# Two-layer conditioned transformer on one core: the first layer's division of heads 0 to 7 moves behind a set of maxima, its projection ahead of a set of scores

**Profile.** One profiled execution on the slowest core, in us unless ns is written; L12 is line 12 of the kernel. 1 busy time (PEld: TensorE's weight loads), 2 busy tenths in 40 slices (PEclk: granted clock), 3 DMA queues, 4 the chain that ended last, 5 costly groups with the idle time before them and its releaser, 6 DMA issues.

```text
span 929.4 us, 16907 instructions
## 1 busy us (share of the span) xinstructions
PE 835.3 (90%) x6288; PEld 651.4 (70%) x6288; DVE 581.3 (63%) x1360; ACT 459.8 (49%) x1238; POOL 143.6 (15%) x153
## 2 busy tenths in 40 slices
PE   5746789999999887979989999999999999999997
PEld 1334557777677765757877788788787877887775
DVE  4775686867868564766664666566665675664710
ACT  2335456445463354445443745647457447465421
POOL 1221222223221120001000101011111010110111
PEclk9768799999999999889999999999999999999999
DMA  8240000000000000000011001001000010010000
GB/s 302 92 187 1 13 1 2 18 18 2 19 1 18 19 1 18 1 1 19 1 46 48 22 2 35 1 1 35 1 27 9 2 35 1 1 35 1 17 19 34
DMA packets 12543, 25.70 MB, mean 28 GB/s; under 512 B 2040, under 2 KB 7184, under 8 KB 11952
## 3 DMA queue, kind: packets, MB, share of 16 engines
q1 hardware_dynamic: 12464, 24.63, 7.7%
HBM read 22.46 MB, written 2.16 MB: 26 GB/s over the span
## 4 chain that ended last, share of the span: by engine, by line
PE 72%; DVE 16%; issue 5%; ACT 5%; SPq 1%; DMA 1%; POOL 0%; DVEq 0%; POOLq 0%; ACTq 0%
PE T L484 10%; PE T L341 9%; PE V L446 6%; PE T L364 6%; PE R L467 6%; PE T L353 6%; PE R L501 6%; PE T L383 5%; DVE nm L1082 4%; PE T L320 3%; PE T L492 2%; PE T L394 2%; PE R L432 2%; ACT pt L843 2%; PE R L484 2%
## 5 line engine op out<-in xcount | busy, mean ns | idle before, releaser
L853 ACT ACTIVATE pt<-T,negb 128x256 f32<-128x256 f32 x256 | 117.8, 475 | 57.2 <-DVE negb L1091 57.1
L484 PE MATMUL T<-h,ffn 128*128 128x256 f32 x576 | 134.3, 385 | 2.2 <-ACT pt L853 1.8
L1113 DVE TENSOR_TENSOR qk<-T,qk 128x512 fp32r<-128x512 f32 x64 | 44.3, 691 | 128.0 <-ACT qk L819 128.0
L484 PEld LDWEIGHTS T<-h,ffn 128*128 128x128 f32 x576 | 108.2, 192 | 18.4 <-issue 3.1
L341 PE MATMUL T<-hx,w_high 128*128 128x256 f32 x512 | 107.3, 293 | 4.1 <-issue 2.2
L1082 DVE TENSOR_REDUCE nm<-T 128x2 f32<-128x512 f32 x128 | 79.2, 680 | 46.0 <-PE T L394 45.8
L865 ACT COPY osb<-V 128x256 f32<-128x256 f32 x64 | 23.9, 373 | 160.8 <-PE V L446 160.4
L843 ACT ACTIVATE pt<-T 128x512 f32<-128x512 f32 x128 | 66.1, 603 | 66.8 <-PE T L417 66.8
L1100 DVE TENSOR_SCALAR pt<-pt,rinv 128x256 f32<-128x256 f32 x256 | 94.6, 432 | 2.2
L1088 DVE TENSOR_REDUCE negm<-T 128x2 f32<-128x512 f32 x128 | 82.0, 681 | 16.5 <-PE T L353 16.5
L341 PEld LDWEIGHTS T<-hx,w_high 128*128 128x128 f32 x512 | 83.7, 190 | 4.6 <-issue 4.4
(11 more groups left out here) (145 smaller groups left out, 1439.3 us busy)
## 6 DMA issues: line engine op xcount, KB each, us to landing
g<-gates SPq DMA_DIRECT2D x24, 256.0 KB, 3.4
w_raw<-in_W_qkv SPq DMA_DIRECT2D x1, 3072.0 KB, 10.0
X<-in_x SPq DMA_DIRECT2D x8, 256.0 KB, 10.3
ffn<-in_W SPq DMA_DIRECT2D x2, 1024.0 KB, 6.2
out<-X SPq DMA_DIRECT2D x8, 256.0 KB, 2.5
w_raw<-in_adaT SPq DMA_DIRECT2D x2, 768.0 KB, 5.5
w_raw<-in_W_mod SPq DMA_DIRECT2D x2, 768.0 KB, 8.4
wo<-in_W_out SPq DMA_DIRECT2D x1, 1024.0 KB, 12.1
```

The costliest lines, as they stand in the source:

```text
L484: ins = mm(bank[:, j * NTOK:(j + 1) * NTOK], ws[:, k, c:c + P], h2[:, k, :], start=(k == 0), stop=(k == FT - 1))
L853: ins = a.activation(weight(n, 2 * u + hh)[:, c], bank[:, c], ACT.Exp, bias=negb[:, u % 2, hh, t:t + 1], scale=SCALE[1], accum_out=rsum[:, ...
```

**Old kernel.**

| quantity | value |
|---|---|
| time, median of 3 runs | 930.23 us (929.85 to 930.46) |
| profiled execution, its own time | 931.21 us |
| its span | 929.4 us |
| TensorE matmul busy | 835.3 us (90%) |
| VectorE busy | 581.3 us (63%) |
| ScalarE busy | 459.8 us (49%) |
| GpSimd busy | 143.6 us (15%) |
| chain that ended last, whole span | TensorE 72%, VectorE 16%, issue 5%, ScalarE 5% |
| the same from 60 to 420 us, largest lines | L484 11.8%, VectorE maxima L1082 9.3%, issue 8.7% |
| mean granted TensorE clock | 0.962 of full speed |

**Reference program.**

```python
def _L0_cond_ref(x, c, positions, norm1_w, qkv_w, q_norm_w, k_norm_w, proj_w, proj_b, norm2_w, w1, w3, w2, ada_w, ada_b):
    B, N, C = x.shape                                   # 8, 256, 256
    H, D = (HEADS, HEAD_DIM)                            # 16, 16
    mod = (c @ ada_w.T + ada_b)[:, None, :]
    sh_msa, sc_msa, g_msa, sh_mlp, sc_mlp, g_mlp = jnp.split(mod, 6, axis=-1)
    h = modulate(rmsnorm(x, norm1_w), sh_msa, sc_msa)
    qkv = (h @ qkv_w.T).reshape(B, N, 3, H, D)
    q, k, v = (qkv[:, :, 0], qkv[:, :, 1], qkv[:, :, 2])
    q = rmsnorm(q, q_norm_w)
    k = rmsnorm(k, k_norm_w)
    q_r, k_r = apply_rope3d(q[..., :ROPE_DIM], k[..., :ROPE_DIM], positions)
    q = jnp.concatenate([q_r, q[..., ROPE_DIM:]], axis=-1)
    k = jnp.concatenate([k_r, k[..., ROPE_DIM:]], axis=-1)
    attn = jnp.einsum('bnhd,bmhd->bhnm', q, k) * D ** (-0.5)
    attn = jax.nn.softmax(attn, axis=-1)
    o = jnp.einsum('bhnm,bmhd->bnhd', attn, v).reshape(B, N, C)
    x = x + g_msa * (o @ proj_w.T + proj_b)
    h2 = modulate(rmsnorm(x, norm2_w), sh_mlp, sc_mlp)
    ff = jax.nn.silu(h2 @ w1.T) * (h2 @ w3.T) @ w2.T
    return x + g_mlp * ff

# layer 1, with 16 heads of 64, layer norms and biases:
# x = x + g_msa * (attention(modulate(layernorm(x))) @ W_out + b_out)
# x = x + g_mlp * (gelu(modulate(layernorm(x)) @ W1 + b1) @ W2 + b2)
```

**Modification.** Three blocks move; no operation is added, removed or altered. On VectorE, `normalise(n, 0)` moves from the end of step 6 to step 7, behind that step's maxima. On TensorE, `project_first(n - 1)` in step 3 moves ahead of the scores of that step, and so takes its bank before them. On VectorE, the product that reads that bank, `gate_projected(n - 1)`, moves ahead of the maxima of step 3.

```diff
--- TensorE
                     for m in first(n):
                         if u % 2 == 0:
                             scores_T(m, u // 2)
+                    if u == 3:
+                        for m in first(b):
+                            project_first(m)
                     for m, v in unit_at(n, u + 5):
                         for m in first(m):
                             if u % 2:
                                 scores(m, v // 2)
...
                     if u == 3:
-                        for m in first(b):
-                            project_first(m)
                         for m in coming(n):
                             turned("xnT", m, xn, xn_ok)
--- VectorE
                         for m in second(m):
                             unit_heads(m, w)
+                    if u == 3:
+                        for m in first(b):
+                            gate_projected(m)
                     for m, w in unit_at(n, u + 5):
                         for m in first(m):
                             if u % 2:
                                 maxima(m, w)
                                 maxima(m, w + 1)
...
                     if u == 3:
-                        for m in first(b):
-                            gate_projected(m)
                         for m in first(d):
                             swiglu(m, 2)
...
                         for m in first(d):
                             gate_down(m)
+                    if u == 7:
                         for m in first(n):
                             normalise(m, 0)
-                    if u == 7:
                         for m in first(f):
                             scale_heads(m, 0)
                         for m in first(b):
                             swiglu(m, 0)
```

**Effect.** The kernel now needs 0.54% less time.

The changed kernel took 926.64 us (median of 22 runs, 921.9 to 928.5) against 930.2 us (median of 22 runs, 928.37 to 932.71). The ratio is 0.9946, with a 95% interval of 0.9933 to 0.996: faster by 0.4 to 0.67%, which is 3.7 to 6.2 us.

What follows compares the result with a forecast made beforehand. The prediction took TensorE as busy almost throughout a full turn of layer 0, so only its stops, mainly for VectorE, could shrink. Its terms, 2.8 + 2 - 1 + 1 = 4.8 us saved, gave 925.4 us, between 921.0 and 929.3.

Steps and rivals of the forecast that it cites:

- Of 1.39 us I keep about 0.13 per turn: Full turns of layer 0, stop ahead of the transposed scores: division behind the maxima moves most of the wait, saving 0.13 us.
- The projection fills that gap: about 0.42 us per turn: Step 3 of full turns: the ready projection, issued first, fills the 0.44 us stop ahead of the scores, saving about 0.42 us.
- There nearly the whole 1.85 us counts, about 2 with what follows: Start of the second turn, 7.25 us stop ahead of the scores: earlier maxima save nearly 1.85 us, about 2 in all.
- Maxima up to 1.99 us later cost about 1 us: Step 3 of the second turn, with no feed-forward to fill: maxima up to 1.99 us later cost about 1 us.
- The last turns of layer 0 give about 1: Last turns of layer 0: a gain of about 1 us.
- The way to the other side: Every full turn: late step 3 maxima hold the next matmuls about 1 us, about 933 us; slower by over 0.2%: chance 0.09.

**Why the prediction was right, and where its terms were off.**

The forecast was 925.4 us, between 921.0 and 929.3; measured were 926.64 us, and by the ratio 925.2 (0.9946 x 930.2). The direction and the mechanism, stops of TensorE that shrink where VectorE held its banks, held. That the size came so near is in part luck, as the paragraph on the granted clock says. Turn n is the one with the softmax of sequence n: turn 1 is the second turn of the forecast, and turn 7 has the last softmax of layer 0.

**The main cause.** The larger part of the gain is the division's, at the two ends of layer 0, where TensorE waited for the maxima behind it. With the division moved alone the kernel took 0.9965 of the time before (0.9951 to 0.9978), about 3.3 us of the 5.0 that the whole change gave (0.9946). At the start of turn 1 the stop for the maxima fell from 7.25 to 5.41 us, because the division no longer stands ahead of them; in turn 7 two stops for maxima, of 1.12 and 0.39 us, went. The projection issued first fills a stop in every full turn: three full turns took 114.91 us in place of 116.72, 0.60 us each, at full granted clock in both, and 1.4 of these 1.81 us are idle time of TensorE. How much of this reached the time of the whole kernel is not resolved: the interval of the whole change (0.9933 to 0.996) and that of the division alone overlap, and the projection moved alone was slower (1.0041) or, with turn 1 in the old order, no faster (1.0001). That the clock alone is not the gain was shown by filling the stop ahead of turn 1 with matmuls, whose results are overwritten, in the old order: the stretch from the first matmul of turn 1 to its query and key projection fell from 18.21 to 15.77 us, and the time stayed (1.0002), because TensorE then waited 3.86 us for VectorE at the next turn.

**"Of 1.39 us I keep about 0.13 per turn"** (the division behind the maxima, in a full turn): right in kind, smaller in size. With the division moved alone a full turn was 0.04 to 0.07 us shorter. The stop moved, as forecast, to the scores one step on (0.99 to 1.33 us), which need the bank that the SwiGLU product frees. Putting the division behind that product as well took that stop away, shortened the full turn by a further 0.75 to 0.78 us, and gave 0.9903 of the time before; 0.24 to 0.61 us came back as a wait for the following maxima.

**"The projection fills that gap: about 0.42 us per turn"** (the stop of 0.44 us ahead of the scores of step 3): it gave 0.55 to 0.57, read from the full turns of the kernel with the projection moved alone. The stop was longer than the 0.44 us in the profile's bracket: from the start of the matmuls ahead of it to the next matmul it took 2.40 us with the stop and 1.80 without, so it was 0.60 us by the starts. The condition that the gating product frees its bank in time was needed: with that product behind the maxima TensorE stopped for 2.72 us in step 3 and the kernel took 947.85 us.

**"There nearly the whole 1.85 us counts, about 2 with what follows"** (the division, at the start of turn 1): the stop fell by 1.84 us. With the division moved alone, turn 1's query and key projection started 3.36 us earlier, of which 0.91 stood ahead of the change, so 2.45.

**"Maxima up to 1.99 us later cost about 1 us"** (behind the early projection in turn 1): 1.49 us at about the same clock (17.32 against 15.83 us from the turn's first matmul to its query and key projection, each with the stop ahead of turn 1 filled; the division's place differs between them too), and 0.68 us without the filling (18.27 against 17.59, the second with the division moved alone). So the term itself was fair; the wait behind the late maxima was 1.52 to 1.53 us. What it lacks is the clock, which can fall behind that wait: with the projection moved alone the query and key projection behind it took 4.98 us in place of 3.70. In all turns the projection alone was slower than before (1.0041), and without turn 1 equal to it (1.0001).

**"The last turns of layer 0 give about 1"**: in the profiled pair the stretch from turn 5's query and key projection to turn 7 gave 1.75 us and the one from there to layer 1's first projection 1.15, of which the full turns' share of the first is about 0.6. So this term was nearer 2 there. With the division moved alone the first gave 1.24 us and the second lost 0.93.

**What the sum left out** is the granted clock. In the profiled pair the span fell by 8.7 us, but 7.1 us of this is busy time of TensorE, for the same matmuls, at a mean granted clock of 0.971 against 0.962; what the stops alone gave can't be read from that pair. Of the 22 executions, twelve ran at 0.962 to 0.964, the clock of the profiled execution before; their median of 927.4 us is 2.8 us under the kernel before. The ten at 0.971 to 0.972 have a median of 922.6 us, 7.6 us under it. No execution took 925.4 us: the forecast of 4.8 us lies between the two groups, and how near the median comes to it depends on how many executions fall into each. The clock is likely also why the parts do not add up: the projection moved from turn 2 on, without the division, gave 0.55 to 0.57 us per full turn, and about 2 us were lost again from turn 7 to layer 1 (134.01 us against 131.66), with TensorE busy 1.9 us longer for the same matmuls; with the division moved too, that stretch took 131.48 us.

**The way to the other side**, late maxima of step 3 holding the next matmuls in every turn, did not come in full turns, where the feed-forward matmuls of step 3 cover the 2.48 us of maxima; it came in turn 1, which has none, as the forecast had it.

What stays open is why one execution is granted the higher clock and another not: the traces are of one execution each, the whole change has none from its lower group, and no run set the clock apart from the order in turns 6 and 7.

**What to carry to other kernels.**

When a wait on an engine that is nearly always busy is to be shortened by reordering, look at what the same engine waits for next, and on which instruction of the other engine: if the moved work still stands ahead of that one, the wait only moves (here 1.33 of 1.39 us), and the work has to go behind both. Early work in a ring of buffers pays only if its reader moves with it (2.72 us of stop otherwise), and in a turn where the work that covers it is missing, it may have to keep its old place. Parts measured alone need not add up: 0.9965 and 1.0041 gave 0.9946 together. And the spans of two profiled executions are not to be compared without their busy times and granted clocks: here 7.1 of 8.7 us were busy time of the same matmuls.

**What the runs showed of the hardware that was not expected.**

A stop of TensorE costs more than its length when the granted clock falls behind it from 2.4 to 1.2 GHz. With the gating product put back behind the maxima, TensorE stopped for 2.72 us, the matmuls that followed took 5.38 us at a granted clock of 0.68 over them, against 3.62 us for the same matmuls where there was no such stop, and a full turn grew by over 4 us. The Trainium skill, "TensorE: Matmul & The Clock Gate", section "The HAM clock gate (the "warmup" mystery)", says that the clock has these two levels and is set by how busy TensorE has been recently. The traces agree: with the 7.25 us ahead of turn 1 filled, the granted clock from 85 to 105 us was 1.00, without the filling 0.73:

```profile
85.00:105.00 20.00, 16.27 (x162) 9.64 (x163) 18.09 (x44) 8.52 (x21) 4.03 (x5) 1.00 0.01 2
```

```profile
85.00:105.00 20.00, 9.83 (x135) 6.39 (x132) 17.30 (x42) 6.88 (x17) 4.15 (x6) 0.73 0.01 1
```

(the first is the kernel before with 8 filling matmuls, the second the kernel before.)

An fp32 matmul of 128x128 by 128x512 took 0.876 us and stands in the trace as two records; whoever sizes a filling by one record's time overruns by a factor of two.

The releaser that a timeline names for a stop can be the wrong one of several that a matmul waits for: in three of four turns it named the exponentials for a stop that went away when only the order of SwiGLU product and division was changed. In one of these turns the exponentials had ended 0.77 us before the matmul began, and the product 0.22 us before.

A stop can also be longer than the bracket says: the one of 0.44 us was 0.60 us by the starts of the matmuls around it.
